# A recommender tower on one core: product rounds of 64 samples in two PSUM banks, and both ends of the kernel reordered

**Trace summary.** The page is one execution under the profiler, slowest core; times in us unless marked ns, Lnnn a source line. Parts: engine busy times, 40 slices in busy tenths (PEclk is TensorE's granted clock), DMA queues, the critical chain, the costliest instruction groups (busy, mean ns, idle before and its releaser), DMA issues.

```text
span 552.0 us, 12824 instructions
## 1 busy us (share of the span) xinstructions
PE 516.9 (94%) x4337; PEld 424.2 (77%) x4337; DVE 246.9 (45%) x501; ACT 256.4 (46%) x504; POOL 396.7 (72%) x415
## 2 busy tenths in 40 slices
PE   0768999999999999999999998999999999999996
PEld 0556888888788787888788787888878887788884
DVE  3664543535254343635235352543436353362544
ACT  3765545363444545344443533545353453533542
POOL 6777777777777777777777777777777777777700
PEclk9978999999999999999999999999999999999999
DMA  7886221222222222222221222222222222222100
GB/s 183 261 262 178 55 66 53 54 55 55 66 55 54 56 55 64 56 56 55 65 55 51 53 54 65 55 50 56 55 63 53 54 54 64 53 54 54 53 6 2
DMA packets 26553, 38.82 MB, mean 70 GB/s; under 512 B 12510, under 2 KB 16078, under 8 KB 26488
## 3 DMA queue, kind: packets, MB, share of 16 engines
q0 software_dynamic: 13152, 26.96, 18.9%
q1 hardware_dynamic: 10410, 9.95, 6.1%
q10 hardware_dynamic: 2926, 1.09, 0.8%
HBM read 37.96 MB, written 0.01 MB: 69 GB/s over the span
## 4 chain that ended last, share of the span: by engine, by line
PE 65%; POOL 17%; DMA 7%; issue 7%; SPq 2%; ACT 2%; DVE 1%; DVEq 0%; ACTq 0%
POOL gathered L331 17%; PE p_hid L712 14%; PE p_hid L714 14%; PE p_hid L713 14%; PE p_prod L784 10%; PE p_group L682 7%; DMA gathered<-tbl_dram,idx 3%; DMA w_stage<-w_dense_dram 3%; PE p_group L669 2%; PE p_group L670 2%; PE p_hid_t L749 1%; ACT emb L380 1%; SPq L282 1%; SPq L301 1%; DVE w_low L495 1%
## 5 line engine op out<-in xcount | busy, mean ns | idle before, releaser
L331 POOL DMA_INDIRECT gathered<-tbl_dram,idx x411 | 396.5, 965 | 127.3 <-issue 115.6
L712 PE MATMUL p_hid<-w_high,emb_high 128*128 128x512 f32 x424 | 180.6, 426 | 0.0
L714 PE MATMUL p_hid<-w_high,emb_low 128*128 128x512 f32 x424 | 168.2, 397 | 0.0
L713 PE MATMUL p_hid<-w_low,emb_high 128*128 128x512 f32 x424 | 166.9, 394 | 0.0
L510 DVE TENSOR_TENSOR emb_low<-p_group,emb_high 128x384 fp32r<-128x384 f32 x144 | 79.2, 550 | 152.2 <-ACT emb L380 151.7
L365 ACT ACTIVATE emb_high<-p_group 128x384 fp32r<-128x384 f32 x144 | 69.7, 484 | 153.1 <-PE p_group L682 135.7
L380 ACT ACTIVATE emb<-p_group 128x384 f32<-128x384 f32 x144 | 124.0, 862 | 0.0
L682 PE MATMUL p_group<-identity,gathered 128*128 128x128 f32 x411 | 73.0, 285 | 27.2 <-DMA gathered<-tbl_dram,idx 27.0
L714 PEld LDWEIGHTS p_hid<-w_high,emb_low 128*128 128x128 f32 x424 | 80.4, 190 | 19.0
L713 PEld LDWEIGHTS p_hid<-w_low,emb_high 128*128 128x128 f32 x424 | 81.1, 191 | 12.6
L712 PEld LDWEIGHTS p_hid<-w_high,emb_high 128*128 128x128 f32 x424 | 80.9, 191 | 12.1
(11 more groups left out here) (86 smaller groups left out, 368.0 us busy)
## 6 DMA issues: line engine op xcount, KB each, us to landing
fetched<-tbl_dram SPq DMA_DIRECT2D x640, 0.5 KB
w_stage<-w_dense_dram SPq DMA_DIRECT2D x27, 256.0 KB, 4.1
gathered<-tbl_dram,idx POOLq DMA_INDIRECT x411
pick_ids<-ids_rows_dram ACTq DMA_DIRECT2D x7, 125.0 KB
w_stage<-w_pairs_dram SPq DMA_DIRECT2D x3, 252.0 KB
w_stage<-w_dram SPq DMA_DIRECT2D x2, 256.0 KB, 4.5
w_stage<-tbl_dram SPq DMA_DIRECT2D x2, 250.0 KB
ctx_sb<-ctx_rows_dram ACTq DMA_DIRECT2D x14, 13.5 KB, 1.7
```

What stands on the lines that cost most here:

```text
L331: pool.indirect_dma_start(gathered[:, slot, k, :], None, tables[f], bass.IndirectOffsetOnAxis(ap=idx[:, t, f:f + 1], axis=0),).then_inc(gr ...
L712: nc.tensor.matmul(dst, high, w_high, start=start, stop=False)
L713: nc.tensor.matmul(dst, high, w_low, start=False, stop=False)
L714: return nc.tensor.matmul(dst, low, w_high, start=False, stop=stop)
```

**Timings so far.**

| | before |
|---|---|
| time, median of 3 executions | 553.62 us (553.55 to 555.03) |
| time of the profiled execution | 553.91 us |
| its span | 552.0 us |
| TensorE matmul (PE) busy | 516.9 us, 94% |
| GpSimd (POOL) busy | 396.7 us, 72% |
| ScalarE (ACT) busy | 256.4 us, 46% |
| VectorE (DVE) busy | 246.9 us, 45% |
| gathers on GpSimd | 411, mean 965 ns, median 944 ns, first at 2.7 us and last at 523.2 us |
| idle before a gather | 115.6 us by "issue" (379 times) and 9.4 us behind TensorE's transposes (31 times), the longest of either 0.3 us |
| TensorE waiting for gathers to land | 27.0 us, of which 21.2 us in the first 80 us |
| chain that ended last | PE 65%, POOL 17%, DMA 7%, issue 7% |

**Reference program.**

```python
e = jnp.stack([tbl_0[ids[:, 0]], ..., tbl_26[ids[:, 26]]], axis=1)   # 2048 x 27 x 128
interactions = jnp.einsum('bfd,bgd->bfg', e, e)
z = jnp.concatenate([e.reshape(B, -1), interactions[:, _TRIU_I, _TRIU_J]], axis=1)
h = jnp.concatenate([z, dense_ctx], axis=1)                  # 2048 x 3823
h = jnp.maximum(h @ W_top1 + b_top1, 0.0)                    # 512
h = jnp.maximum(h @ W_top2 + b_top2, 0.0)                    # 256
y = h @ W_top3                                               # 1
```

**Change tried.** A tile now has two double rounds of 64 samples: rounds 0 and 1, in two banks, behind group 8, and rounds 2 and 3 behind group 1 of the next tile. One copy of ScalarE and two of VectorE take both banks of a double round. At the start, the numbers of all later tiles, the dense numbers (one load in place of one a tile) and other small arrays are loaded between the weights or behind them, from arrays laid out by partition, and in tile 0 layer 1 of a group comes ahead of the transposes of the group two steps on. At the end, the low half of tile 14's hidden layer and its layer 2 come earlier (ahead of the last tile's rounds), and the last tile's second bias is added by a matmul with the identity in place of an addition on VectorE. Only tile 15 keeps single rounds.

```diff
...
@@ -251,13 +251,16 @@
             return bass.AP(products, first * (ROWS_Q + 1),
                            [[WIDE * ROWS_Q, P], [ROWS_Q + 1, rows], [ROWS_Q, DELTAS]])
 
-        def round_products(t, r):
-
-            bank = last_prod_bank[r] if t == LAST else p_prod[:, r % 2, :]
-            return bank[:, 0:BLOCKS * 2 * NF].rearrange("p (k u c) -> p u c k", u=2, c=NF)
-
-        def round_columns(r):
-            return prod[:, :, r * BLOCKS:(r + 1) * BLOCKS]
+        def copied_products(t, r):
+
+            if t == LAST:
+                return last_prod_bank[r][:, 0:BLOCKS * 2 * NF].rearrange("p (k u c) -> p u c k", u=2, c=NF)
+            return p_prod[:, :, 0:BLOCKS * 2 * NF].rearrange("p r (k u c) -> p u c r k", u=2, c=NF)
+
+        def copied_columns(t, r):
+            if t == LAST:
+                return prod[:, :, r * BLOCKS:(r + 1) * BLOCKS]
+            return prod[:, :, 2 * r * BLOCKS:2 * (r + 1) * BLOCKS].rearrange("p c (r k) -> p c r k", r=2)
 
         block = ctx.enter_context(nc.Block())
 
@@ -293,21 +296,22 @@
                     sp.dma_start(fetched[b + k:b + k + 1, n % 2, :], tables[FETCHED][bass.ds(rows[k], 1), :]).then_inc(
                         rows_fetched[n % 2], 16)
 
-            sp.dma_start(idx[:, 0:1, :], ids_t[:, 0:1, :]).then_inc(ids_loaded[0], 16)
+            sp.dma_start(idx[:, 0:1, :], ids[:, 0:1, :]).then_inc(ids_loaded[0], 16)
             sp.dma_start(identity[:], eye).then_inc(identity_loaded, 16)
             for n in range(STAGES):
                 load_weight(n)
-            sp.dma_start(idx[:, 1:TILES, :], ids_t[:, 1:TILES, :]).then_inc(ids_loaded[1], 16)
+            sp.dma_start(table_row_sb[:], table_row).then_inc(table_row_loaded, 16)
+            sp.dma_start(pick_ids_first[:], picked_t[0].partition_broadcast(PICK_ROWS)).then_inc(pick_ids_loaded, 16)
+            for n in range(STAGES, len(STAGED)):
+                load_weight(n)
+                if n == 8:
+                    sp.dma_start(idx[:, 1:TILES, :], ids[:, 1:TILES, :]).then_inc(ids_loaded[1], 16)
+                if n == 22:
+                    sp.dma_start(ctx_sb[:], ctx_rows).then_inc(ctx_loaded, 16)
             sp.dma_start(fetch_ids_sb[:], fetch_ids.rearrange("(t b) -> t b", b=P)).then_inc(fetch_ids_loaded, 16)
-            sp.dma_start(table_row_sb[:], table_row).then_inc(consts_loaded, 16)
-            sp.dma_start(pick_ids_first[:], picked_t[0].partition_broadcast(PICK_ROWS)).then_inc(pick_ids_loaded, 16)
-            for t in range(2):
-                sp.dma_start(ctx_sb[:, t, :], ctx_t[:, t, :]).then_inc(ctx_loaded[t], 16)
             sp.dma_start(b1_sb[:], b1_t).then_inc(consts_loaded, 16)
             sp.dma_start(b2_rows[:], b2.partition_broadcast(P)).then_inc(consts_loaded, 16)
             sp.dma_start(w3_rows[:], w3.partition_broadcast(P)).then_inc(consts_loaded, 16)
-            for n in range(STAGES, len(STAGED)):
-                load_weight(n)
             sp.wait_ge(fetch_ids_loaded, 16)
             for n in range(len(FETCH_TILES)):
                 for b in range(0, P, LOADED):
...
@@ -396,9 +396,10 @@
 
             def copy_first(t, r):
 
-                act.wait_ge(round_done, t * ROUNDS + r + 1)
+                act.wait_ge(round_done, t * ROUNDS + (r + 1 if t == LAST else 2 * r + 2))
                 wait(act, rows_done, 2 * t)
-                nc.scalar.activation(round_columns(r), round_products(t, r)[:, 0], ACT.Copy).then_inc(first_copied, 1)
+                nc.scalar.activation(copied_columns(t, r), copied_products(t, r)[:, 0],
+                                     ACT.Copy).then_inc(first_copied, 1)
 
             def pairs_high(t):
                 act.wait_ge(pairs_transposed, t + 1)
...
@@ -444,11 +445,8 @@
             group_copies(0, 0)
             group_copies(0, 1)
             for k, (t, n) in enumerate(ORDER):
-                if n in (0, 1, 2, 3) and 1 <= t < LAST:
-                    copy_first(t - 1, n)
-                if t == LAST and n in (0, 1, 2):
-                    for r in {0: (0, 1), 1: (2,), 2: (3,)}[n]:
-                        copy_first(t - 1, r)
+                if n in (0, 2) and t >= 1:
+                    copy_first(t - 1, n // 2)
                 if k + 2 < len(ORDER):
                     ahead_t, ahead = ORDER[k + 2]
                     if (ahead_t, ahead) == (LAST, GROUPS - 2):
...
@@ -512,27 +508,32 @@
 
             def copy_second(t, r):
 
-                dve.wait_ge(first_copied, t * ROUNDS + r + 1)
+                dve.wait_ge(first_copied, t * COPIES + r + 1)
                 for h in range(HALVES):
                     rows = slice((2 * h + 1) * SLOT, (2 * h + 2) * SLOT)
-                    nc.vector.tensor_copy(round_columns(r)[rows], round_products(t, r)[rows, 1]).then_inc(second_copied, 1)
+                    nc.vector.tensor_copy(copied_columns(t, r)[rows],
+                                          copied_products(t, r)[rows, 1]).then_inc(second_copied, 1)
 
             def products_to_rows(t):
 
-                dve.wait_ge(second_copied, (t + 1) * ROUNDS * HALVES)
+                dve.wait_ge(second_copied, (t + 1) * COPIES * HALVES)
                 wait(dve, pairs_placed, t)
+                wait(dve, hid1_low_done, t)
+                if t == 0:
+                    nc.vector.memset(pairs[:, CTX:NF, DELTAS], 0.0).then_inc(zeroed, 1)
                 nc.vector.transpose(products[:, 0:NF - 1, :], prod[:, 1:NF, :]).then_inc(rows_done, 1)
                 nc.vector.transpose(products[:, NF - 1:WIDE, :], prod[:, 0:WRAP, :]).then_inc(rows_done, 1)
                 dve.wait_ge(rows_done, 2 * (t + 1))
                 wait(dve, pairs_transposed, t)
                 nc.vector.tensor_copy(pairs[:, :, 0:DELTAS], diagonals(0, NF)).then_inc(pairs_placed, 1)
-                dve.wait_ge(ctx_loaded[t % 2], (t // 2 + 1) * 16)
-                nc.vector.tensor_copy(pairs[:, :, DELTAS], ctx_sb[:, t % 2, :]).then_inc(ctx_used, 1)
+                dve.wait_ge(ctx_loaded, 16)
+                nc.vector.tensor_copy(pairs[:, 0:CTX, DELTAS], ctx_sb[:, t, :]).then_inc(ctx_used, 1)
 
             def last_products_to_rows(t):
 
-                dve.wait_ge(second_copied, (t + 1) * ROUNDS * HALVES)
+                dve.wait_ge(second_copied, (t * COPIES + ROUNDS) * HALVES)
                 dve.wait_ge(pairs_placed, t)
+                dve.wait_ge(hid1_low_done, t)
                 nc.vector.transpose(products[:, 0:NF - 1, :], prod[:, 1:NF, :]).then_inc(rows_done, 1)
                 nc.vector.transpose(products[:, NF - 1:WIDE, :], prod[:, 0:WRAP, :]).then_inc(rows_done, 1)
 
...
@@ -589,9 +591,11 @@
                 dve.wait_ge(w_low_done, len(STAGED))
                 dve.wait_ge(hid2_done, t + 1)
                 wait(dve, y_ready, t)
-                nc.vector.tensor_tensor(hid2[:], p_hid2[:, 0:HID2], b2_rows[:], ALU.add).then_inc(bias2_done, 1)
-                dve.wait_ge(bias2_done, t + 1)
-                nc.vector.scalar_tensor_tensor(out=hid2[:], in0=hid2[:], scalar=0.0, in1=w3_rows[:],
+                summed = p_hid2[:, 0:HID2] if t == LAST else hid2[:]
+                if t < LAST:
+                    nc.vector.tensor_tensor(hid2[:], p_hid2[:, 0:HID2], b2_rows[:], ALU.add).then_inc(bias2_done, 1)
+                    dve.wait_ge(bias2_done, t + 1)
+                nc.vector.scalar_tensor_tensor(out=hid2[:], in0=summed, scalar=0.0, in1=w3_rows[:],
                                                op0=ALU.max, op1=ALU.mult,
                                                accum_out=y[:, t:t + 1]).then_inc(y_ready, 1)
 
@@ -601,26 +605,21 @@
             group_low(0, 0)
             group_low(0, 1)
             for k, (t, n) in enumerate(ORDER):
-                if n in (0, 1, 2, 3) and 1 <= t < LAST:
-                    copy_second(t - 1, n)
-                if n == 3 and 1 <= t < LAST:
+                if n in (0, 2) and t >= 1:
+                    copy_second(t - 1, n // 2)
+                if n == (3 if t < LAST else 2) and t >= 1:
                     products_to_rows(t - 1)
-                if t == LAST and n in (0, 1, 2):
-                    for r in {0: (0, 1), 1: (2,), 2: (3,)}[n]:
-                        copy_second(t - 1, r)
-                    if n == 2:
-                        products_to_rows(t - 1)
                 if k + 2 < len(ORDER):
                     ahead_t, ahead = ORDER[k + 2]
                     if (ahead_t, ahead) == (LAST, GROUPS - 3):
                         copy_hid1(LAST - 1)
-                    if (ahead_t, ahead) == (LAST, GROUPS - 1):
+                    if (ahead_t, ahead) == (LAST, GROUPS - 2):
                         hid1_to_low(LAST - 1)
                     if ahead == "pairs":
                         pairs_low(ahead_t - 1)
                     else:
                         group_low(ahead_t, ahead)
-                if n == 0 and t == 0:
+                if n == 0 and t == 2:
                     dve.wait_ge(consts_loaded, CONSTS * 16)
```

(66 more changed lines are left out.)

**Predicted.** GpSimd's gathers and TensorE were taken to run level, so only savings behind 469.5 us count: 0.5 + 0.8 + 0.4 = 1.7 us, perhaps 0.3 more; 553.6 - 2.0 = 551.6 us, 8 times in 10 between 550.2 and 553.2.

**Outcome.** The edit hardly moved the run time (+0.27%).

The changed kernel takes 556.09 us (median of 34 executions, 551.96 to 558.43); the kernel before, executed beside it, took 554.86 us (551.91 to 558.09). The ratio is 1.0027, 95% interval [1.0014, 1.0040]: the change makes the kernel a little slower. Single executions of either kernel scatter by several us, so the two profiled ones (557.63 us after, 553.91 us before) stand further apart than the medians.

What follows compares the result with a forecast made beforehand.

Steps and rivals of the forecast that it cites:

- the last shared wait: TensorE's last wait for a gather on the chain of waits, the landing at 469.5 us; savings ahead become longer waits.
- the change leaves the number and the order of the gathers alone, so savings ahead of the wait become a longer wait: Ahead of 469.5 us: nearly all savings of the start and of the merged rounds become a longer wait for gathers.
- the larger copies of ScalarE and VectorE have slack: Copies of ScalarE and VectorE, made larger by the change: claimed to have slack and not sit on the path.
- the merge: TensorE's merged rounds: two 0.14 us passages fewer per tile, 4.2 us over 15 tiles, only 0.5 us behind 469.5 us.
- the end: Last tile: layer 2 of tile 14 fills TensorE's idle gap, about 0.8 us; bias addition leaves the path, 0.4 us.
- perhaps 0.3 us from gathers less stretched during the weight load: Weight load at the start: gathers less stretched there, perhaps 0.3 us more saved.
- the one way to a slower time: Last tile's rounds 0.5 us later, pair transposes waiting for copies, tile 0's held ring shifting gathers 2 us: 555 us; slower 0.05.

**Why the prediction was wrong about the time.**

The kernel was forecast at 551.6 us, 2.0 us below the 553.62 us of the kernel before, and took 556.09 us. The kernel before, executed beside it, took 554.86 us, so 1.2 us of the miss lie in the kernel before; the change itself cost 1.2 us where it was to give 2.0 us.

**Main cause.** GpSimd's 411 gathers, issued back to back, set the pace of the kernel, and the change made this chain longer. What it saves on TensorE only makes TensorE wait longer for gathers (27.0 to 34.5 us). Behind the last wait for a gather that both kernels share, the changed one is 1.4 us faster, yet by the medians it is 1.2 us slower: so its gathers must have come about 2.6 us later there, an estimate from these two numbers (4.8 us in the two profiles, which show a slow execution of the changed kernel and a fast one of the kernel before). They come later because VectorE instructions that read two operands from SBUF hold up a gather that starts while they run. By how much the gathers together exceed 0.945 us each went from 8.2 to 13.2 us, of which 3.8 and 6.7 us under one VectorE instruction, the one-hot comparison for feature 26 (1.22 us, twice in every even tile), and in the nine profiles with all gathers the last gather starts at 515.0 to 515.8 us plus this excess. That the place of the one-hot moves the time was tried: delaying it by 0.9 us in the kernel before, with two repeated bias additions on VectorE, made that kernel 0.81% slower (558.55 us, ratio 1.0081 [1.0062, 1.0100]); delaying it by 0.46 us in the changed kernel brought that back to the time of before (0.9993 [0.9976, 1.0010], undelayed 1.0025 [1.0010, 1.0041] on the same chip). How much of the loss is the one-hot's is not shown: with it cut to an eighth in both kernels from tile 4 on, the changed one was still 1.3 us slower (552.95 against 551.61 us).

**Right: savings ahead of the last shared wait are hidden.** The prediction held that TensorE and GpSimd run level and that only what lies behind the last wait for a gather counts. With 25 of the 411 gathers left out in both kernels the changed one was 11.3 us faster (535.35 against 546.70 us); with all of them in place nothing of this is left.

**Wrong: the step "the change leaves the number and the order of the gathers alone, so savings ahead of the wait become a longer wait".** It took the times of the gathers as fixed. They are not: 8.2 us of the kernel before was already gathers stretched by VectorE, which a mean of 965 ns beside a median of 944 ns in the page told (411 x 0.021 us is 8.6 us). After the change it was 13.2 us, in a second profile 13.1 us. In most even tiles TensorE starts on a gather that just landed, and VectorE's one-hot follows a fixed time behind: 21.97 us in tile 12 before (wait over at 404.31, one-hot at 426.28) and 21.56 us after (408.15, 429.71). These 0.4 us are a third of the 1.25 us between two gathers. In tile 12 they move the one-hot from 0.03 us behind the start of a gather, where it stretches none, to 0.37 us ahead of one, which then takes 1.67 us. Not every tile follows: before, the one-hot already fell ahead of a gather in tiles 8 and 10 (1.99 and 1.80 us), and after, it missed in tile 4. Counted over the seven tiles, the first one-hot holds a gather by more than 0.2 us in two before, in six and five in the two profiles of the changed kernel, in three with the changed kernel's one-hot delayed, and in all seven with that of the kernel before delayed. By the profiles the one-hots' share of the excess is 3.2 to 4.3 us in the kernel before, with the new start alone and with the double rounds alone, 6.4 and 6.7 us in two of the changed kernel, and 7.2 us where the one-hot was delayed in the kernel before.

**Right, but too narrow: that the larger copies of ScalarE and VectorE have slack and do not sit on the path.** TensorE hardly waits for them, and they hold no gather: in the eleven traces 166 gathers started inside a VectorE copy of the products, over 0.2 us ahead of its end, and took 0.94 to 0.96 us. What was left out are VectorE's other instructions, which act through GpSimd. Cutting the one-hot of the even tiles 4 to 14 to an eighth made either kernel about 3 us faster (to 551.61 and 552.95 us), with VectorE busy less than half of the time.

**Mis-sized: the merge.** Going into and out of a round of product matmuls was put at 0.14 us, and two such passages fewer a tile at 4.2 us over 15 tiles. With 25 gathers left out in both kernels it measured 0.60 us a tile, 9.0 us. The missing half is in the rounds: 64 matmuls in one go take 2.01 us, two separate rounds 2 x 1.08 us. In the full kernel it turns into waits for gathers.

**Nearly right: the end.** 1.7 us were forecast behind the last shared wait (0.5 for the rounds, 0.8 for the idle time of TensorE that layer 2 of tile 14 fills, 0.4 for the bias addition); 1.4 us came in the profiles: 82.35 us before, 80.95 us after. The later gathers cost more than that.

**Wrong: "perhaps 0.3 us from gathers less stretched during the weight load".** What the gathers took too long under VectorE's weight splits and first one-hots (tiles 0 and 1) went up from 2.9 to 4.6 us in the profiles. It varies from one execution to the next (2.9 to 4.1 us in four profiles with the old start, 3.8 to 4.6 us in five with the new one), and the new start alone, put into the kernel before, changed no time that could be measured (1.0001 [0.9985, 1.0018]). The same run speaks against the one way to a slower time that the prediction named and that lies at the start, a gather ring held up in tile 0.

**What stays open.** Which of VectorE's instructions the loss of 1.2 us comes from. For the one-hot speaks that delaying it takes the loss away; against it, that cutting it in both kernels leaves the changed one 1.3 us slower (ratios 0.9966 [0.9952, 0.9980] and 0.9944 [0.9925, 0.9964]). The parts do not add up either: the double rounds alone, put into the kernel before, measured 1.0022 [1.0003, 1.0040] and the new start alone 1.0001, so that with a tail 1.4 us (0.25%) shorter no loss would be left, where 0.27% was measured; and the one profile of the double rounds shows an excess only 0.8 us above that of before. How the loss splits between the one-hot, the stretches at the start and other VectorE instructions is not settled at the resolution of these runs (about 1 us).

**Why a gather is held.** The trace shows that a gather which starts inside a one-hot is held: all 14 such gathers of the kernel before with the one-hot delayed end 0.81 to 0.83 us after the one-hot, while one that started 0.03 us ahead of a one-hot took its usual 0.95 us. The Trainium skill, SBUF — State Buffer, section "Who interferes with whom", says that a VectorE instruction with two SBUF inputs contends with a GpSimd instruction that reads SBUF, and that the order of issue decides which of the two is blocked. The trace agrees: in tile 14 of the kernel before, a gather whose record starts 0.03 us inside that of a one-hot was not held, and there the one-hot took 1.28 us in place of 1.22:

```profile
491.61 1.28 DVE L586 TENSOR_TENSOR pick<-pick_ids,table_row_sb 125x1024 fp32r<-125x1024 int32 x1
491.64 0.94 POOL L331 DMA_INDIRECT gathered<-tbl_dram,idx  x1 [0.30 <-issue]
```

The same section of the Trainium skill takes `tensor_tensor` not to stall the building of descriptors, and calls that inferred. For these gathers, which take their row numbers from a tile in SBUF, the measurement differs and decides: one-hots stalled them by 0.2 to 1.0 us. That it is the reading of the row numbers that is held was not tried.

**What to carry to other kernels.**

Where one engine's chain of work, issued back to back, sets the pace, as the 411 gathers do here, cutting another engine's time only adds waits; price a change by what it does to that chain, and test it by thinning the chain. A chain's mean above its median is a sign that something stretches it: look for what runs on the other engines inside each long one. An instruction of an engine that is idle half of the time can be on the path by holding up the chain, and then its place in time counts as well as its length: delaying the one-hot by 0.9 us cost 0.81%, cutting it to an eighth gave about 3 us. A change that shifts such an instruction by a fraction of the chain's pitch can cost what it saves elsewhere.

A profile shows one execution. Where executions scatter by several us, ask where the profiled one lies among the others before reading the difference of two profiles as that of two kernels.

**What the hardware showed that was not expected.**

Over the eleven traces, take the gathers that start more than 0.06 us behind the start of a VectorE instruction and more than 0.2 us ahead of its end. In all 275 cases where it had two inputs in SBUF, the gather ended 0.81 to 0.83 us after it; in none of 629 cases where it read from PSUM was the gather held (0.94 to 0.96 us).

A VectorE instruction need not have two SBUF inputs to hold a gather: the copy of the pair rows, SBUF to SBUF, did so in all of 26 cases (timeline of the changed kernel).

```profile
131.65 0.49 DVE L528 COPY pairs<-products 128x351 f32<-128x351 f32 x1
131.77 1.18 POOL L335 DMA_INDIRECT gathered<-tbl_dram,idx  x1 [0.30 <-issue]
```

The gather ends 0.81 us after the copy, as behind a one-hot.

TensorE's product matmuls cost less in a row of 64 (31.4 ns each) than in rows of 32 (33.8 ns each), apart from the 0.14 us for going in and out.
